# Attention weights built as max(base, ratio) times mask, with the last three source tiles multiplied bank by bank

### What is the reference?

```python
def attention(h, adj, W, a, slope):          # x is (1354, 128), adj is (1354, 1354)
    Wh = h @ W
    f1, f2 = Wh @ a[:128], Wh @ a[128:]
    e = leaky_relu(f1[:, None] + f2[None, :], slope)
    att = softmax(where(adj > 0, e, NEG_INF), axis=1)
    return elu(att @ Wh)

x = x + attention(layernorm(x), adj, L0_gnn_W, L0_gnn_a, 0.2)
x = x + experts8(layernorm(x))
h = layernorm(x) @ L1_gnn_W0                  # W0 is folded into the next W
for W, a in ((W1, a1), (W2, a2), (W3, a3)):
    h = attention(h, adj, W, a, 0.01)
x = x + h
x = x + experts6(layernorm(x))
x = x + plain_attention(layernorm(x), adj, ...)
x = x + linear(layernorm(x))
x = x + attention(layernorm(x), adj, L3_gnn_W, L3_gnn_a, 0.2)
x = x + experts16(layernorm(x))
```

### What does the change do?

A weight is now max(base of target, ratio of source) times mask. Each target's weights are divided by a factor of the target that the softmax cancels, and the factor of the source moves into the values (`wh_scaled`, by ScalarE, one 128x129 copy per tile). Both exponentials are taken of 128x11 columns, since f1 is now a column next to f2 (the values are 130 wide); the base is spread as rows into three PSUM banks by 11 transposes, and VectorE reads it there. `prob` has four buffers, and the loop over source tiles is unrolled. The last three source tiles are multiplied bank by bank, so the banks finish one after another. VectorE computes the positive part from PSUM and the elu as min(exp - 1, positive part), ahead of each chunk of the norm that follows; GpSimd no longer adds the positive part. The plain attention keeps its order. The diff is cut to its core; the removed VectorE code of a scored layer is in the listing above.

```diff
@@ -40,6 +40,9 @@
 LN_EPS = 1e-5
 BANK = 512
 AW = D + 1
+VW = D + 2
+TAIL = 3
+PROBS_AHEAD = 4
 SLOTS = 3
 
 
@@ -52,7 +55,7 @@
 SPLIT = [256, 128, 512]
...
-HEAD_KEEP = 6
+HEAD_KEEP = 4
...
+        f2_max = sb("f2_max", [P, 1])
+        exponents = sb("exponents", [P, 2, NT])
+        factors = sb("factors", [P, 2, NT])
+        node_scale = sb("node_scale", [P, NT])
+        prob = [sb(f"prob{b}", [P, NP]) for b in range(PROBS_AHEAD)]
+        low = prob[2:4]
...
-        f2_max = ps[:, MISC, 0:1]
+        wh_scaled = wh_rest
+        base_rows = ps[:, ROW_BANKS:ROW_BANKS + NCH, :].rearrange("p b n -> p (b n)")[:, 0:NP]
...
-            def add_relu(n):
-
-                pool.wait_ge(x_shifted, [1, 2, 4][n])
-                for b, t0, k in GROUPS:
-                    pool.wait_ge(relu_made, NG * n + b + 1)
-                    xs = x[:, t0:t0 + k, :]
-                    pool.tensor_tensor(xs, xs, xn[:, t0:t0 + k, :], ALU.add).then_inc(relu_added, 1)
+            def add_beta():
+
+                pool.wait_ge(xn_dve, NCH * (NORMS["G2"] + 1))
+                pool.wait_ge(xn_act, NCH * (NORMS["G2"] + 1))
+                pool.tensor_tensor(x[:], x[:], beta[:].unsqueeze(1).to_broadcast([P, NT, D]), ALU.add).then_inc(x_shifted, 1)
...
-            def rows_from_tiles(tiles, wait_chunk, use):
+            def rows_from_tiles(tiles, wait_chunk, use, used_early=1):
 
                 for c, (c0, w) in enumerate(CHUNKS):
                     wait_chunk(c)
@@ -625,8 +610,9 @@
                         m = pe.transpose(ps[:, ROW_BANKS + c, (t % TPB) * P:(t % TPB + 1) * P], tiles[:, t, :], ident[:])
                     m.then_inc(rows_made, 1)
                     if c == 1:
-                        use(0)
-                for c in range(1, NCH):
+                        for early in range(used_early):
+                            use(early)
+                for c in range(used_early, NCH):
...
-            def f1_row(g, c):
-
-                c0, w = CHUNKS[c]
-                wait_input_chunk(GATS[g][0], c)
-                pe.matmul(row_bank(c), wa1_rep[g][:], inT[:, c0:c0 + w], start=True, stop=True).then_inc(f1_made, 1)
...
-                if alpha is not None:
-                    f1_row(g, 0)
-                    pe.wait_ge(f2_top_made, a + 1)
-                    pe.transpose(ps[0:1, MISC, 1:1 + P], f2_top[:], ident[:]).then_inc(f2_top_turned, 1)
-                    f1_row(g, 1)
-                    pe.wait_ge(f2_top_all_made, a + 1)
-                    pe.matmul(ps[:, MISC, 0:1], ones[0:1, :], f2_top_all[:], start=True, stop=True).then_inc(f2_max_spread, 1)
-                    for c in range(2, NCH):
-                        f1_row(g, c)
-                    pe.wait_ge(wh_copied, NG * (g + 1))
-                    if g:
-                        keep_clock(HEAD_KEEP, NG - 1)
...
+                a = SCORED.index(g)
+                probs = (NCH + NT - 1) * a
+
+                pe.wait_ge(f2_top_made, a + 1)
+                pe.transpose(ps[:, MISC, 0:P], f2_top[:].to_broadcast([P, P]), ident[:]).then_inc(f2_top_turned, 1)
+                if g:
+                    keep_clock(HEAD_KEEP, NG - 1)
+                pe.wait_ge(factors_made, a + 1)
+                for c, (c0, w) in enumerate(CHUNKS):
+                    for t in range(c0 // P, (c0 + w) // P):
+                        m = pe.transpose(ps[:, ROW_BANKS + c, (t % TPB) * P:(t % TPB + 1) * P],
+                                         factors[:, 0, t:t + 1].to_broadcast([P, P]), ident[:])
+                    m.then_inc(base_spread, 1)
+
+                def neighbours(j, bank, first=False, last=False):
+                    _, t0, n = GROUPS[bank]
+                    for t in range(t0, t0 + n):
+                        if first and t % TPB == 0:
+                            pe.wait_ge(prob_made, probs + t // TPB + 1)
+                        m = pe.matmul(ps[:, bank, (t - t0) * AW:(t - t0 + 1) * AW], prob[j % PROBS_AHEAD][:, cols(t)],
+                                      wh_scaled[:, j, :], start=first and t == t0, stop=last, skip_group_check=True)
+                    return m
+
+                pe.wait_ge(wh_scaled_made, NT * a + 1)
+                for bank in range(NG):
+                    m = neighbours(0, bank, first=True)
+                m.then_inc(prob_used, 1)
+                for j in range(1, NT - TAIL):
+                    pe.wait_ge(prob_made, probs + NCH + j)
+                    pe.wait_ge(wh_scaled_made, NT * a + j + 1)
+                    for bank in range(NG):
+                        m = neighbours(j, bank)
+                    m.then_inc(prob_used, 1)
+                for bank in range(NG):
+                    for j in range(NT - TAIL, NT):
+                        if bank == 0:
+                            pe.wait_ge(prob_made, probs + NCH + j)
+                            pe.wait_ge(wh_scaled_made, NT * a + j + 1)
+                        m = neighbours(j, bank, last=j == NT - 1)
+                    m.then_inc(att_made, 1)
+
...
+                rows_from_tiles(hp, wait_chunk, values(2 + i), used_early=2)
...
-                a = SCORED.index(g) if alpha is not None else None
-                PROBS = NCH + NT - 1
 
                 for b, t0, n in GROUPS:
                     act.wait_ge(wh_made, NG * g + b + 1)
-                    act.activation(wh[:, t0:t0 + n, 1:AW + 1], tiles_in(b, n, AW), ACT.Copy).then_inc(wh_copied, 1)
+                    act.activation(wh[:, t0:t0 + n, 1:VW + 1], tiles_in(b, n, VW), ACT.Copy).then_inc(wh_copied, 1)
                 if alpha is None:
                     return
-                act.wait_ge(f2_shifted, a + 1)
-                act.activation(f2_exp[:], f2_shift[:], ACT.Exp).then_inc(f2_exp_made, 1)
-                for c, (c0, w) in enumerate(CHUNKS):
-                    act.wait_ge(f1_read, NCH * a + c + 1)
-                    act.activation(low[0][:, c0:c0 + w], f1_pos[:, c0:c0 + w], ACT.Exp, bias=f2_alpha[:, 0:1],
-                                   scale=alpha - 1.0).then_inc(low_made, 1)
-
-                def lower(j, b, first=False):
-
-                    if not first:
-                        act.wait_ge(prob_made, PROBS * a + NCH + j - 2)
-                    act.activation(low[b][:], f1_pos[:], ACT.Exp, bias=f2_alpha[:, bass.ds(j, 1)],
-                                   scale=alpha - 1.0).then_inc(low_made, 1)
-
-                lower(1, 1, first=True)
-                with act.Fori(1, (NT - 1) // 2) as k:
-                    lower(2 * k, 0)
-                    lower(2 * k + 1, 1)
-                lower(NT - 1, 0)
+                a = SCORED.index(g)
+                act.wait_ge(exponents_made, a + 1)
+                act.activation(factors[:], exponents[:], ACT.Exp, scale=1.0 - alpha).then_inc(factors_made, 1)
+                act.activation(node_scale[:], exponents[:, 1, :], ACT.Exp, scale=alpha).then_inc(node_scale_made, 1)
+                act.wait_ge(node_scale_made, a + 1)
+                for t in range(NT):
+                    act.activation(wh_scaled[:, t, :], wh[:, t, 0:AW], ACT.Copy,
+                                   scale=node_scale[:, t:t + 1]).then_inc(wh_scaled_made, 1)
                 for b, t0, n in GROUPS:
-                    act.wait_ge(hp_made, NG * (a + (g > 4)) + b + 1)
+                    act.wait_ge(hp_made, NG * g + b + 1)
                     act.activation(hp_exp[:, t0:t0 + n, :], hp[:, t0:t0 + n, :], ACT.Exp).then_inc(hp_exp_made, 1)
-                    if g in ADDED_ELU:
-                        act.activation(xn[:, t0:t0 + n, :], hp[:, t0:t0 + n, :], ACT.Relu).then_inc(relu_made, 1)
...
+                probs = (NCH + NT - 1) * a
+                dve.wait_ge(wh_copied, NG * (g + 1))
+                f2, minus_f1 = wh[:, :, AW], wh[:, :, AW + 1]
+                link(dve.tensor_reduce(f2_top[:], f2[:, 0:NT - 1], AX_X, ALU.max))
+                dve.tensor_tensor(f2_top[0:LAST, :], f2_top[0:LAST, :], f2[0:LAST, NT - 1:NT], ALU.max).then_inc(f2_top_made, 1)
+                dve.wait_ge(f2_top_turned, a + 1)
+                dve.tensor_reduce(f2_max[:], ps[:, MISC, 0:P], AX_X, ALU.max).then_inc(f2_max_made, 1)
+                dve.wait_ge(f2_max_made, a + 1)
+                dve.tensor_scalar(exponents[:, 0, :], minus_f1, f2_max[:, 0:1], 0.0, ALU.subtract, ALU.min)
+                dve.scalar_tensor_tensor(exponents[:, 1, :], f2, f2_max[:, 0:1], real[:], ALU.subtract,
+                                         ALU.mult).then_inc(exponents_made, 1)
+                dve.wait_ge(factors_made, a + 1)
+                for c, (c0, w) in enumerate(CHUNKS):
+                    dve.wait_ge(base_spread, NCH * a + c + 1)
+                    dve.scalar_tensor_tensor(prob[0][:, c0:c0 + w], base_rows[:, c0:c0 + w], factors[:, 1, 0:1],
+                                             maskT[:, 0, c0:c0 + w], ALU.max, ALU.mult).then_inc(prob_made, 1)
+                for j in range(1, NT):
+                    if j >= PROBS_AHEAD:
```

(107 more changed lines are left out.)

103 lines of the change are left out of this document (21 added, 82 removed).

### What does the profiler show before the change?

The page is one execution under the profiler, slowest core; times in us unless marked ns, Lnnn a source line. Parts: engine busy times, 40 slices in busy tenths (PEclk is TensorE's granted clock), DMA queues, the critical chain, the costliest instruction groups (busy, mean ns, idle before and its releaser), DMA issues.

```text
span 620.2 us, 10320 instructions
## 1 busy us (share of the span) xinstructions
PE 497.0 (80%) x3441; PEld 400.9 (65%) x3452; DVE 336.4 (54%) x976; ACT 254.7 (41%) x459; POOL 172.7 (28%) x267
## 2 busy tenths in 40 slices
PE   1648988899998988979969997987898539868770
PEld 1437957899876976958927875974597425545440
DVE  3845684633365756757665337248467573323333
ACT  3815636344326535446445644013653202323222
POOL 6910042000020000000150004025502327777771
PEclk9998998999989989999988999888999658998995
DMA  8910000011010000000000100048000200111104
GB/s 310 291 43 1 0 1 10 18 34 34 10 27 1 1 1 0 0 1 0 2 0 14 35 6 1 1 157 252 0 0 2 94 7 26 34 36 44 31 15 138
DMA packets 22683, 25.98 MB, mean 42 GB/s; under 512 B 5194, under 2 KB 18194, under 8 KB 22644
## 3 DMA queue, kind: packets, MB, share of 16 engines
q1 hardware_dynamic: 19124, 21.19, 10.4%
q0 software_dynamic: 3232, 4.09, 2.6%
q10 hardware_dynamic: 288, 0.20, 0.1%
HBM read 22.86 MB, written 4.56 MB: 44 GB/s over the span
## 4 chain that ended last, share of the span: by engine, by line
PE 57%; DVE 14%; DMA 8%; POOL 7%; issue 7%; ACT 6%; POOLq 0%; SPq 0%; DVEq 0%; ACTq 0%
PE ps L703 23%; PE ps L800 8%; DMA low<-x_rows,low 3%; PE ps L662 3%; PE ps L883 3%; DMA hp<-in_adj 3%; POOL rstd L509 2%; PE ps L782 2%; PE ps L756 2%; PE ps L758 2%; PE ps L757 2%; POOL y_rows L567 2%; PE ps L605 2%; PE ps L625 1%; PE ps L652 1%
## 5 line engine op out<-in xcount | busy, mean ns | idle before, releaser
L703 PE MATMUL ps<-wh,prob 128*128 (+1 forms) x1210 | 140.2, 278 | 11.0 <-DVE prob L1243 5.6
L703 PEld LDWEIGHTS ps<-wh,prob 128*128 128x128 f32 x1210 | 137.8, 194 | 15.1 <-issue 14.2
L1254 DVE SCALAR_TENSOR_TENSOR prob<-low,f_exp,maskT 128x1408 f32<-128x1408 f32 x50 | 83.9, 1684 | 37.3 <-PE ps L703 33.6
L1019 ACT ACTIVATE low<-f_pos,f_alpha 128x1408 f32<-128x1408 f32 x50 | 72.8, 1466 | 36.2 <-DVE prob L1254 35.7
L1337 DVE SCALAR_TENSOR_TENSOR x<-ps,disp,x 128x128 f32<-128x128 f32 (+1 forms) x154 | 42.4, 342 | 55.5 <-PE ps L800 55.5
L527 POOL TENSOR_TENSOR x<-x,xn 128x384 f32<-128x384 f32 (+1 forms) x12 | 12.7, 1087 | 204.0 <-ACT xn L1031 204.0
L1067 ACT ACTIVATE w_in<-ps,w_exp 128x512 f32<-128x512 f32 (+1 forms) x84 | 49.4, 635 | 42.7 <-PE ps L758 38.5
L800 PE MATMUL ps<-w_exp,w_in 128*128 128x128 f32 (+1 forms) x484 | 58.0, 280 | 0.0
L800 PEld LDWEIGHTS ps<-w_exp,w_in 128*128 128x128 f32 (+1 forms) x484 | 56.4, 192 | 0.3
L605 PE MATMUL ps<-maskT,ident_h 128*128 128x512 bf16 x181 | 46.6, 413 | 11.2 <-DVE moments L1181 10.5
L988 ACT ACTIVATE xn<-x,shift,rstd 128x128 f32<-128x128 f32 x56 | 24.1, 484 | 61.0 <-POOL shift L510 60.9
(11 more groups left out here) (234 smaller groups left out, 819.6 us busy)
## 6 DMA issues: line engine op xcount, KB each, us to landing
w_in<-in_L_ffn_w SPq DMA_DIRECT2D x2, 2048.0 KB, 11.5
low<-in_adj SPq DMA_DIRECT2D x4, 677.0 KB, 7.2
prob<-in_adj SPq DMA_DIRECT2D x4, 677.0 KB, 10.2
w_exp<-in_L_ffn_W SPq DMA_DIRECT2D x16, 128.0 KB, 2.1
w_exp<-in_L_ffn_expert_w SPq DMA_DIRECT2D x18, 64.0 KB, 1.9
x_rows<-xn SPq DMA_DIRECT2D x4, 256.0 KB, 2.2
hp<-in_adj SPq DMA_DIRECT2D x1, 677.0 KB
hp_exp<-in_adj SPq DMA_DIRECT2D x1, 677.0 KB, 12.5
```

What stands on the lines that cost most here:

```text
L703: m = pe.matmul(ps[:, bank, (t - t0) * AW:(t - t0 + 1) * AW], left[:, cols(t)], right, start=first and t == t0 and q == 0, stop=last and q ...
L1019: act.activation(low[b][:], f1_pos[:], ACT.Exp, bias=f2_alpha[:, bass.ds(j, 1)], scale=alpha - 1.0).then_inc(low_made, 1)
L1254: dve.scalar_tensor_tensor(prob[b][:], low[b][:], f2_exp[:, bass.ds(j, 1)], mask, ALU.max, ALU.mult).then_inc(prob_made, 1)
```

### How fast was the old version?

| | before |
|---|---|
| time, median of 3 | 619.57 us |
| profiled execution, time | 621.95 us |
| profiled execution, span | 620.2 us |
| mean granted TensorE clock | 0.934 |
| PE busy | 497.0 us (80%) |
| DVE busy | 336.4 us (54%) |
| ACT busy | 254.7 us (41%) |
| POOL busy | 172.7 us (28%) |
| the chain that ended last, by engine | PE 57%, DVE 14%, DMA 8%, POOL 7%, issue 7%, ACT 6% |
| the largest line of that chain | L703, the neighbour matmuls, 23% |

### Faster or slower?

New time over old: 0.9735, so faster.

The kernel after takes 603.49 us (median of four, 602.30 to 604.46) against 619.50 us; the ratio is 0.9735, with a 95% interval of 0.9706 to 0.9764. The profiled execution took 604.46 us, span 602.7 us. The forecast was 594 us with a range of 587 to 602 us, so the time lies above the range: the gain was 16 us and not 26 us. In the runs of the experiments a few executions of the kernel before took about 612 us and most about 620 us, which widens the intervals there.

The account below looks back on a forecast made before the run. TensorE was taken to set the pace inside scored layers, so only heads and tails could shorten: 12.5 + 7 + 6.5 us, 26 us in all, taking 619.6 to 594 us, with a range of 587 to 602.

Parts of the forecast that it names:

- tails between chained layers: From multiplication's end (221.57) to next transposes (226.91), 5.3 us would become about 1.7 us, saving 3.6 us twice, 7 us.
- tails before a norm: From first divide to last normalised tile, 13.4 us, would shorten by 2.2 us, three times, 6.5 us.
- Front: Scored layer's head, from the f2 maximum's transpose to full pace: 2.5 us saved in each of five layers, 12.5 us.
- stall after the first source tile: At a scored layer's head, 2.1 us of stalls would fall to about 0.8 us.
- Steady pace: Inside a scored layer TensorE sets the pace, about 2.3 us per source tile; about 27 us of multiplication stays.
- feared slow read of PSUM: VectorE's weight tiles take 3.0 us, not 1.684, pacing 50 full tiles; about 625 us; chance of slower 0.03.

### Why was the prediction right about the front and wrong about the sum?

**Main cause of the gain.** The scored layers' fronts, from the transpose of the f2 maximum to the end of the multiplication, became 14.1 us shorter in five layers (167.8 to 153.6 us), because nothing large stands between the small vectors and the first two tiles of weights. With this part alone and the old tail the kernel took 607.70 us, against 619.98 us before. With large exponentials of ScalarE put back ahead of the weights, half of it, 7.1 us, was lost again, so this half is shown; for the other half the cause is read from the traces and not isolated.

**Which steps failed.** The forecast gain was 26 us and the span fell by 17.5 us. The two tails between chained layers were 4.1 us short of it, the three tails before a norm 2.6 us short, and the rest of the program, which the sum put at nothing, took 3.5 us more; the fronts gave 1.6 us more than forecast.

**Front: right.** The prediction said 2.5 us in each layer, 12.5 us in all: a wait of 3.0 us to the first work, and less stall after the first source tile. Measured: 3.02 us to the first multiplication in layers 2 to 5 where it was 4.44 us, 27.5 us of multiplication instead of 29.1 us, together 3.0 us in each of four layers and 2.2 us in the first, 14.1 us in all.

**Steady pace: right, with one reading wrong.** It said that TensorE sets the pace and that halving ScalarE's work there buys nothing. VectorE's 1.678 us tiles wait only for TensorE. The feared slow read of PSUM, 3.0 us for a tile, did not come. Its 2.3 us for a source tile divided by ten a piece of the chain that ended at the first bank; from 198.51 to the true end at 223.34 us it is 2.48 us for a source tile, so the stall after the first one was 1.8 us and not 2.1 us.

**Tails between chained layers: the term that failed most.** A tail runs from the end of the multiplication to the next stage's first work. The prediction took the multiplication to end where the chain has its last piece of it, at 221.57 us, and booked 5.3 us of tail to the next transposes. That was where the first bank ended. TensorE worked on until 223.34, and VectorE had started beside it. The transposes at 226.91 that it took for the next ones are the second group; the first began at 225.51. TensorE's timeline before and after the change (start us, us):

```profile
225.51 0.65 PE L625 MATMUL ps<-ident,hp 128*128 128x128 f32 x4 [2.16 <-DVE hp L1280]
```

```profile
219.07 0.66 PE L610 MATMUL ps<-ident,hp 128*128 128x128 f32 x4 [0.46 <-DVE hp L1246]
```

So the wait was 2.17 us and not 5.3 us, and early banks took 1.7 us from it, not 3.6 us. The forecast was 3.6 us twice, 7 us; measured were 2.2 and 0.7 us, 2.9 us. Two things make up the difference from 1.7 us. The change forms the values of two chunks before the last transposes, which made its tail 1.04 us longer than the 6.46 us of the kernel with three tiles bank by bank and the old tail code. And in the old kernel the two tails were 9.69 and 8.24 us with the same code, so 1.45 us of the first gain is the clock and not work removed. The windows from the first transposes to the next f2 transpose in that kernel (window us, PE, PEld, DVE, ACT and POOL busy with counts, granted clock, DMA share, GB/s):

```profile
225.51:233.03 7.52, 6.76 (x35) 5.61 (x36) 2.39 (x9) 3.92 (x12) 0.00 (x0) 0.77 0.01 2
268.73:274.80 6.07, 5.20 (x36) 3.97 (x36) 2.39 (x9) 3.92 (x12) 0.00 (x0) 1.00 0.00 0
```

Against 9.72 and 9.54 us in the kernel with the new front and old tail, both at a mean clock of 0.77 in this window, the change's 7.50 us at 1.00 is 2.0 to 2.2 us better.

**Tails before a norm: right sign, half the size.** Forecast 2.2 us three times, 6.5 us; measured 1.0, 1.3 and 1.6 us, 3.9 us. The first elu could start 3 us before the end, but VectorE then does one group's divide, positive part, elu and addition and a chunk's statistics in series. VectorE's statistics in the first layer of the kernel before (its multiplication ends at 84.53):

```profile
88.36 0.87 DVE L1178 BATCH_NORM_STATS2 stats<-x 128x6 f32<-128x128 f32 x4
...
90.12 0.87 DVE L1178 BATCH_NORM_STATS2 stats<-x 128x6 f32<-128x128 f32 x4
...
92.44 0.68 DVE L1178 BATCH_NORM_STATS2 stats<-x 128x6 f32<-128x128 f32 x3
```

VectorE there in the kernel after (its multiplication ends at 84.73):

```profile
81.42 0.18 DVE L1236 RECIPROCAL inv_sum<-ps 128x3 f32<-128x3 f32 x1 [0.77 <-PE ps L671]
...
84.56 0.87 DVE L1157 BATCH_NORM_STATS2 stats<-x 128x6 f32<-128x128 f32 x4
85.47 0.38 DVE L1160 BATCH_NORM_AGGREGATE moments<-stats 128x2 f32<-128x6 f32 x4
85.76 0.15 DVE L1236 RECIPROCAL inv_sum<-ps 128x3 f32<-128x3 f32 x1
...
88.35 0.87 DVE L1157 BATCH_NORM_STATS2 stats<-x 128x6 f32<-128x128 f32 x4
...
89.79 0.16 DVE L1236 RECIPROCAL inv_sum<-ps 128x2 f32<-128x2 f32 x1
...
91.88 0.68 DVE L1157 BATCH_NORM_STATS2 stats<-x 128x6 f32<-128x128 f32 x3
```

The last bank was complete at 84.73 and its divide began at 89.79, behind two chunks of norm; the statistics of the three chunks start 3.5 to 3.8 us apart, where in the old kernel they start 1.8 to 2.3 us apart, and those of the last chunk start 0.8 us earlier after the end (7.15 us against 7.91 us).

**Two parts that depend on each other.** The new tail code (VectorE's passes and the order of the value matmuls) is only good with early banks. With one tile bank by bank it made the tails 61.6 us, where the old code has 54.5 us, and the kernel took 618.04 us against 607.70 us: nearly the whole gain of the front was gone. With three tiles, the old tail code gave 45.6 us and 598.36 us, and the new one 46.6 us and 603.49 and 601.64 us in its two sets of runs. Of those 3 to 5 us only 1.0 is in the tails; the remainder lies in stretches that both kernels share.

**What the sum left out: 3.5 us in the rest.** The program outside the five scored layers took 399.0 us before and 402.5 and 401.2 us in two traces of the same kernel after. Between two traces of that kernel the last adjacency tile landed at 42.33 and at 39.51 us, so this 2.8 us is scatter of the load and no effect of the change; the stretch up to the first f2 transpose was 2.4 us longer than before in the one and 0.2 us in the other. From the first expert matmul to the second layer's f2 transpose, 0.9 and 0.7 us came back; no run isolates why. From the router matmul to the last f2 transpose it took 2.3 and 2.9 us more, in both traces. The plain attention layer took 22.2 us for 339 records where it had taken 21.0 us, and the first matmuls of the linear layer took 2.8 us at a granted clock of 0.50 where they had taken 1.55 us at 1.00; both are taken up below.

The forecast sum was 12.5 + 7 + 6.5 = 26 us. The trace has 14.1 + 2.9 + 3.9 - 3.5, which is 17.5 us with rounding; the medians have 16.0 us in the first comparison and 18.8 us in the second.

### What carries over to other kernels?

Take the end of a stage from the engine's own timeline: a chain of waits ends its piece where the first consumer was released, which for a result in four banks is well before the last. Completing banks one after another paid here with the old consumers as well (8.9 us of tail, 2.8 us of them by the clock), while the new code behind the banks, with more work on VectorE, cost 7.0 us of tail when the banks did not come early; so try the order of completion first, alone. And compare stages between traces, not totals: putting the large exponentials back returned 7.1 us to the stage it touched and moved the total by 2.9 us.

### What did the runs show of the hardware that was not expected?

**Where the clock falls moves microseconds about.** In all traces TensorE's granted clock is 1.00 (2.4 GHz), and in some stretches 0.50 (1.2 GHz), up to about 31 us long, behind the last norm. Between chained layers it went with how long TensorE had stood idle between the end of the multiplication and the first transposes: in the ten tails where that was 0.5 us or less (five traces, the kernel after among them) the clock stayed at 1.00 until the next f2 transpose, and in the six where it was 2.2 to 2.8 us (the kernel before, and both kernels with one tile bank by bank) it fell to half in five, at a cost of 1.0 to 1.5 us each. No run changed the idle time alone.

The clock was also at half as the plain attention layer began in the kernel after, behind 2.4 us without a matmul, and stayed at 1.00 in the kernel with large exponentials, which has the same code and 2.2 us without a matmul there. It was at half there in the kernel before as well, so this is not what the change cost. Windows at the start of the layer before, and then in the kernel after and in the one with large exponentials (columns as above):

```profile
387.80:391.20 3.40, 3.40 (x34) 3.40 (x35) 3.30 (x4) 0.00 (x0) 0.00 (x0) 0.54 0.00 0
```

```profile
372.70:376.00 3.30, 3.25 (x34) 3.28 (x35) 3.20 (x4) 0.00 (x0) 0.00 (x0) 0.55 0.00 0
376.00:383.00 7.00, 7.00 (x127) 7.00 (x125) 1.23 (x2) 0.00 (x0) 0.00 (x0) 1.00 0.01 2
383.00:394.00 11.00, 11.00 (x172) 10.21 (x170) 0.00 (x0) 0.00 (x0) 0.00 (x0) 1.00 0.00 0
```

```profile
374.80:395.70 20.90, 20.89 (x343) 20.11 (x344) 4.40 (x6) 0.00 (x0) 0.00 (x0) 1.00 0.00 1
```

The chain has 21.0, 22.2 and 20.9 us for this layer. The Trainium skill, page "TensorE: Matmul & The Clock Gate", section "What's actually happening", says that a clock gate is set by how busy TensorE has recently been; by that the trace agrees in the kernel after, where the half clock follows the idle stretch, and the other kernel shows that an almost equal stretch need not bring it.

**A slower pace at full clock.** In the last window of the kernel after, 172 records took 11 us (15.6 per us), and in the window ahead of it 127 took 7 us (18.1 per us), both at clock 1.00. Before the change there was no such stretch, though its start was at half clock too:

```profile
399.00:409.00 10.00, 10.00 (x178) 9.96 (x175) 0.14 (x1) 0.00 (x0) 0.00 (x0) 1.00 0.01 2
```

That is 17.8 per us, so the slower stretch costs 1.3 us (11 - 172 / 17.8), which covers the difference of 22.2 and 21.0 us. The kernel with large exponentials has it too, with 173 records in 11 us, and so have the other traces with the new code of this layer. The change made this layer's loop take one source tile per pass, not two, which would fit, but a loop of two with the rest of the change wasn't tried, so this cause stays open.

**Half clock in the linear layer.** Its first transposes and matmuls, 14 records, took 2.80 us at a granted clock of 0.50 in the kernel after (window 413.69 to 416.49 us), and 1.55 us at 1.00 before the change (427.57 to 429.12 us) and in the kernel with large exponentials. With the slower pace this makes 2.5 us, about the 2.3 us that this part of the program took more. What brought the half clock there stays open.
